# A two-layer graph kernel on eight cores: where the extra head's work and the main loop's first loads stand in the lead, and the tail's zero matmuls

## The chip, the cores and the metric

The program runs on all 8 cores of one Trainium2 chip, in one launch and with no communication between cores. The metric is the device time in microseconds (us) of the slowest core. Each core computes 16 of the 128 attention heads, and one more beside them (the "extra head"), since its share of the output rows reaches a little into the next core's heads.

## The reference

Two layers on 3327 nodes with 128 features and a weighted adjacency matrix `adj`; both add to `x`, after a layernorm and a relu.

```python
h = relu(layernorm(x)); x = x + relu(normalised(adj + I) @ h @ W0)      # layer 0
h = relu(layernorm(x))                                                   # layer 1, 128 heads of width 8
q, k, v = (h @ Wq.T, h @ Wk.T, h @ Wv.T), each reshaped to (128, n, 8)
a = softmax(einsum('dnh,dmh->dnm', q, k) * 128**-0.5 + adj + adj, axis=2)
x = x + einsum('dnm,dmh->dnh', a, v).reshape(n, 1024) @ Wo.T
```

The softmax runs over 3327 keys for each of 3327 queries of each head, and needs the maximum over the keys first.

## The kernel before, in words

**Stages.** A first stage computes layer 0 and the planes of q, k and v for the core's heads, and stores them to HBM. The second stage, over 80% of the time, is attention: a *sweep* that finds each query's maximum, and a *main loop* that computes the probabilities and their products with v. A last, short stage multiplies by `Wo`.

**The sweep** has 1352 units (`UNITS`), 52 (`XB`) for each block of 256 queries. A unit is one tile of 128 queries by 1024 keys of one head: TensorE writes scores into one of two PSUM tiles `X` (`maximum`, L618, two matmuls on two row groups, L646), VectorE adds `adj` and takes the maximum in one pass (`sweep`, L610). Of every 13 units one (the tenth, `ENDS`) handles four heads' last 256 keys; VectorE adds (L607) and GpSimd takes the maximum in halving steps (`max_end`, L569 to L577). `maximum` waits on `s_t`, which counts VectorE's finished units, so TensorE is at most two units ahead. `max_loads` (L502) issues on SyncE's queue the sweep's loads, each at its unit and after a wait on `s_t`: the tiles `adj_row` (three buffers, 512 KB each), `adj_end`, and the queries `mq`. The fourth `adj_row` tile is issued at unit 10 and first used by unit 26.

**The lead** is the first 76 units (`LEAD`), which run before the main loop starts. In it:

- SyncE issues the sweep's first loads, `extra_loads` (L794: the extra head's `qx`, `kx`, the 128 rows `adj0` of `adj`, and its values `vx` in runs of 32 bytes), then at once the main loop's first loads: five tiles `adj_key` of `adj` transposed (`keys_bias`, L874), `queries(0)`, and eight loads of values (`group_values`, runs of 32 bytes). Only then does it go through `max_loads` for the units 0 to 75.
- ScalarE issues eight loads of the keys `k_res` (`group_keys(act, 0, 0)`, L1055) as soon as the tile's constants are written.
- The extra head (one tile of 128 queries): seven score chunks, one a unit from unit 22 (`XU`; TensorE L839, VectorE L811), the maximum (L815, L817), one exponential over all keys (ScalarE, L821), and from unit 58 (`XV`) groups of four transposes (L850), each copied by ScalarE (L824) and followed, a unit later, by its four products with `vx` (L856). The transposes use the PSUM tiles `S[0]`, `S[1]`, the products `O`. Then ScalarE copies the result and stores it (L826, L828), and waits for that store (`s_xs`) before its first main-loop work.
- In unit 58 VectorE also negates rows of the first query block (L1091).
- From unit 64 TensorE issues two matmuls of a zero tile `warm` a unit (L639) ahead of the unit's own, later one, up to 110 units into the main loop.

**The main loop** is 1488 steps in cycles of 24, written out by hand: each step issues on TensorE, in this order, four probability-by-value matmuls for work 14 steps back (`b`, L1148), one half of a sweep unit (`x`), one score matmul (`0`, L1128), the unit's other half (`y`), and another score matmul (`1`):

```python
ORDER = ("bx0y1",) * 24
```

A job is 128 keys by one query block, for eight heads: eight score matmuls in turn into one of three PSUM tiles `S[b]`, each on top of the probabilities' bias, and each followed by ScalarE's exponential (L1047); the next score matmul into that tile waits for the exponential. Before a job, its `adj_key` tile is copied into `S[b]`: by ScalarE for the first 325 jobs (`turn`, L1062, copy at L1066), by VectorE for the last 39 (L1097). A job is four steps. The query blocks are 512 wide but for the first and the last of the 14, which are 256 wide; each block is 104 steps, the last one steps 1352 to 1455.

The sweep's last unit goes with step 1275. In the remaining 212 steps (the *tail*), `maximum` issues, in every second step, one matmul of the zero tile instead (L626):

```python
if u >= UNITS:
    if rg == 1:
        if u < UNITS + 2:
            pe.wait_ge(s_t, u - 1)

        for _ in range(u % 2):
            nc.tensor.matmul(X[u % 2][:, 1, :], warm[:, 0:P], warm[:], start=True, stop=True)
    return
```

Of the kernel before, what the change touches and what calls it, by code (L numbers as in the profile page):

```python
# [6 lines left out]
P = 128  # L7
# [3 lines left out]
def graph_layers_kernel(nc, n_nodes, n_heads_all, x_own, adj_own, adj, adj_keys, w0, wqkv, wo, ahead_behind, own_next, out):  # L11
# [15 lines left out]
    NT = (N + P - 1) // P  # L27
# [31 lines left out]
    LATER = (0, 0, 0)  # L59
# [55 lines left out]
    with ExitStack():  # L115
# [288 lines left out]
        with ExitStack() as shared:  # L404
# [213 lines left out]
            def maximum(pe, u, rg):  # L618

                if u >= UNITS:  # L620
                    if rg == 1:
                        if u < UNITS + 2:
                            pe.wait_ge(s_t, u - 1)

                        for _ in range(u % 2):
                            nc.tensor.matmul(X[u % 2][:, 1, :], warm[:, 0:P], warm[:], start=True, stop=True)  # L626
                    return
# [22 lines left out]
            with ExitStack() as c4:  # L650
# [131 lines left out]
                XU, XV = 22, LEAD - 18  # L782
# [47 lines left out]
                def extra_products(pe, u):  # L830
# [9 lines left out]
                    i = u - XV  # L840
                    if 0 <= i < len(TURNS):
                        a, m = TURNS[i]
                        if i == 0:
# [3 lines left out]
                        if i >= 2:  # L847
                            pe.wait_ge(s_xc, i - 1)
                        for b in range(m):
                            last = nc.tensor.transpose(S[i % 2][:, b * P:(b + 1) * P], scored[:, (a + b) * P:(a + b + 1) * P], ident[:])  # L850
                        last.then_inc(s_xt, 1)
                    if 1 <= i <= len(TURNS):
                        a, m = TURNS[i - 1]
                        pe.wait_ge(s_xc, i)
                        for t in range(a, a + m):
                            last = nc.tensor.matmul(O[0:H + 1, 0:P], vx[:, t, :], weightT[:, t, :], start=t == 0, stop=t == NT - 1)  # L856
                        if i == len(TURNS):
                            last.then_inc(s_xo, 1)

                with nc.Block() as block:  # L860
                    @block.sync
                    def _(sp):
# [110 lines left out]
                        for j in range(AK):  # L973
                            keys_bias(j)
                        wait(sp, s_set, 3)
                        queries(0)
                        wait(sp, s_vz, 3)
                        group_values(sp, 0, 0)
                        for u in range(LEAD):
                            max_loads(sp, u)  # L980
                        wait(sp, s_st, 64 * maxima_needed(0) + 64)
# [58 lines left out]
                    def _(act):  # L1040
# [12 lines left out]
                        for half in range(2):  # L1053
                            act.wait_ge(s_kz[half], 1)
                        group_keys(act, 0, 0)  # L1055
# [6 lines left out]
                        def turn(f):  # L1062
                            for late in range(2):
                                j, d = job_of(f - late)
# [258 lines left out]
```

## Time and profile before

| what | value |
|---|---|
| median of 3 runs | 2090.91 us (2088.04 to 2102.35) |
| profiled execution, its own time | 2092.85 us |
| its span on the slowest core (core 7) | 2091.1 us |
| spans of the eight cores | 2076.6 to 2091.1 us |
| busy share of the span | PE 89%, DVE 84%, ACT 80%, POOL 58% |

The span is from the first to the last instruction; 1.75 us of the execution lie outside it. Times in rows are microseconds from the span's start, on core 7 unless said otherwise. PE is TensorE, PEld its weight loads, DVE VectorE, ACT ScalarE, POOL GpSimd, SPq SyncE's DMA queue. "PEclk" or "granted clock" is a share of 2.4 GHz: 1.00 is 2.4 GHz and 0.50 is 1.2 GHz. In a row of instructions the time in brackets is the engine's idle time before it and what ended it.

### The profile page before, as it was taken

How to read it: one execution, taken by the hardware profiler on the slowest of the kernel's cores; microseconds unless marked ns; L12 is line 12 of the kernel's file. 1: busy time of each engine (PE TensorE's matmuls, PEld its weight loads, DVE VectorE, ACT ScalarE, POOL GpSimd, SP SyncE). 2: the span in 40 equal slices, each digit the busy share in tenths (PEclk: the TensorE clock that was granted, in tenths of full speed). 3: DMA queues.
4: the chain of work that ended last, by engine and by line, in shares of the span. 5: the costliest groups of instructions: out<-in, count | busy, mean ns of one | idle time of the engine just before them, and what ended most of it. 6: DMA issues, size and time to landing. Idle time of an engine off the chain costs nothing. (4 is left out here: it accounts for less than half of the span.)

```text
span 2091.1 us, 46918 instructions; the slowest of 8 cores (2076.6 to 2091.1 us)
## 1 busy us (share of the span) xinstructions
PE 1869.1 (89%) x18171; PEld 565.9 (27%) x18171; DVE 1764.6 (84%) x2914; ACT 1669.7 (80%) x3366; POOL 1218.8 (58%) x1889
## 2 busy tenths in 40 slices
PE   4345137999999999999999999999999999999998
PEld 3113002332222222222222222222222222222344
DVE  5775469999999999999999999999999999991112
ACT  3103001668999999999999999999999999999874
POOL 2220635676767677686776867777686767752000
PEclk9557558999999999999999999999999999999999
DMA  9994752734344443444554684343434434431211
GB/s 287 323 303 98 115 108 67 138 93 124 109 126 116 116 124 114 126 117 119 131 138 112 139 158 133 115 126 116 125 114 119 124 114 117 116 95 52 74 45 30
DMA packets 201879, 262.16 MB, mean 125 GB/s; under 512 B 95076, under 2 KB 133405, under 8 KB 198071
## 3 DMA queue, kind: packets, MB, share of 16 engines
q1 hardware_dynamic: 200669, 256.53, 45.8%
q10 hardware_dynamic: 986, 2.63, 0.7%
q8 instruction: 142, 2.33, 0.5%
q14 instruction: 82, 0.67, 0.1%
HBM read 250.83 MB, written 8.25 MB: 124 GB/s over the span
## 5 line engine op out<-in xcount | busy, mean ns | idle before, releaser
L1047 ACT ACTIVATE prob<-S 128x512 f32<-128x512 f32 (+1 forms) x2912 | 1431.3, 564 | 91.3 <-PE S L1128 79.1
L610 DVE CUSTOM_DVE_ANT_0 swept<-X,adj_row 128x1024 f16<-128x1024 f32 x1248 | 1459.7, 1220 | 51.5 <-PE X L646 23.4
L1148 PE MATMUL O<-prob,v_pad 128*32 128x256 f32 (+1 forms) x11648 | 885.4, 376 | 8.1 <-ACT o_sb L1075 8.1
L1128 PE MATMUL S<-q_blk,k_res 60*128 60x512 f16 (+1 forms) x2912 | 878.8, 368 | 1.8 <-issue 0.7
L646 PE MATMUL X<-mk,mq 40*128 40x512 f16 x2496 | 752.4, 392 | 74.3 <-DVE m_part L610 40.5
L569 POOL TENSOR_TENSOR sums<-sums 128x512 f32<-128x512 f32 (+4 forms) x520 | 315.4, 607 | 332.9 <-DVE sums L607 298.3
L571 POOL TENSOR_SCALAR sums<-sums 128x512 f32<-128x512 f32 (+4 forms) x520 | 364.1, 700 | 45.5
L1148 PEld LDWEIGHTS O<-prob,v_pad 128*32 128x32 f32 x11648 | 229.3, 108 | 479.5 <-issue 416.4
L574 POOL TENSOR_TENSOR sums<-sums 128x512 f32<-128x512 f32 (+3 forms) x416 | 289.2, 695 | 34.7
L646 PEld LDWEIGHTS X<-mk,mq 40*128 40x128 f16 x2496 | 148.2, 94 | 575.3 <-DVE m_part L610 350.6
L1128 PEld LDWEIGHTS S<-q_blk,k_res 60*128 60x128 f16 x2912 | 208.1, 93 | 167.6 <-ACT prob L1047 109.4
L1066 ACT ACTIVATE S<-adj_key 128x512 f32<-128x512 f32 (+1 forms) x322 | 188.9, 587 | 10.2
L1097 DVE COPY S<-adj_key 128x256 f32<-128x256 f32 (+1 forms) x39 | 20.2, 517 | 137.9 <-ACT prob L1047 137.9
L1008 POOL TENSOR_SCALAR q_blk<-q_blk 24x512 f16<-24x512 f16 (+1 forms) x91 | 130.8, 1437 | 7.8
L107 POOL MEMSET ident<- 128x128 f32 x3 | 0.6, 206 | 230.4 <-POOLq L860 175.1
L607 DVE TENSOR_TENSOR sums<-X,adj_end 128x1024 f32<-128x1024 f32 x104 | 127.0, 1221 | 7.9 <-PE X L644 6.6
L287 DVE TENSOR_REDUCE deg<-row 128x1 f32<-128x3328 f32 x26 | 94.1, 3620 | 34.9 <-DMA row<-in_adj_own 34.8
L371 PE MATMUL agg<-adj_win,hn 128*128 128x512 f32 x52 | 48.4, 1038 | 69.5 <-ACT hn L260 69.5
L610 DVE DVE_READ_ACCUMULATOR2_ANT m_part<- 128x1 f32 x1248 | 104.0, 83 | 0.0
L260 ACT ACTIVATE hn<-xs,h_bias,h_scale 128x128 f32<-128x128 f32 x26 | 12.6, 498 | 101.3 <-POOL h_bias L242 101.3
L644 PE MATMUL X<-mk_end,mq 40*128 40x256 f16 x416 | 63.2, 277 | 8.8 <-DMA mk_end<-k_planes 7.1
L639 PE MATMUL X<-warm 128*128 128x512 f16 x171 | 58.2, 386 | 4.8 <-DVE m_part L610 3.5
(108 smaller groups left out, 494.0 us busy)
## 6 DMA issues: line engine op xcount, KB each, us to landing
adj_row<-in_adj SPq DMA_DIRECT2D x156, 512.0 KB, 4.0
adj_key<-in_adj_keys SPq DMA_DIRECT2D x312, 256.0 KB, 3.6
row<-in_adj_own SPq DMA_DIRECT2D x26, 1664.0 KB, 11.8
adj_end<-in_adj SPq DMA_DIRECT2D x52, 128.0 KB, 2.8
adj_key<-in_adj_keys SPq DMA_DIRECT2D x52, 128.0 KB, 2.6
mq<-q_planes SPq DMA_DIRECT2D x52, 64.0 KB
mk<-k_planes SPq DMA_DIRECT2D x18, 128.0 KB
q_blk<-q_planes SPq DMA_DIRECT2D x36, 64.0 KB
```

Source lines behind the costliest of these rows:

```text
L287: nc.vector.reduce_sum(deg[:, t:t + 1], row[t % RB][:], AX.X).then_inc(s_deg, 1)
L569: nc.gpsimd.tensor_tensor(high, high, low, ALU.subtract).then_inc(s_lx, 1)
L571: nc.gpsimd.tensor_scalar(high, high, 0.0, None, ALU.max).then_inc(s_lx, 1)
L574: nc.gpsimd.tensor_tensor(low, low, high, ALU.add).then_inc(s_lh, 1)
L607: nc.vector.tensor_tensor(sums[i % 2][:], X[u % 2][:].rearrange("p a (b m) -> p (a b) m", m=LC), adj_end[t][:].unsqueeze(1).to_broadcast(( ...
L610: nc.vector.tensor_tensor_reduce(out=swept[u % 2][:], in0=X[u % 2][:], in1=adj_row[gi % 3][:].rearrange("p (a b) -> p a b", a=2), scale=1. ...
L646: done = nc.tensor.matmul(X[u % 2][:, rg, :], mq[x % 3][base:base + XR, d, t * P:(t + 1) * P], mk[c][base:base + XR, d, :], start=True, st ...
L1008: nc.gpsimd.tensor_scalar(rows, rows, -1.0, None, ALU.mult).then_inc(s_qn, 1)
L1047: nc.scalar.activation(prob[born(j, d // 4) % QR][:, d % 4, 0:w], S[b][:, 0:w], ACT.Exp, scale=2.0).then_inc(s_e[b], 1)
L1066: nc.scalar.activation(*bias_ready(act, j + 3), ACT.Copy).then_inc(s_b[j % 3], 1)
L1128: nc.tensor.matmul(S[b][:, 0:w], k_res[base:base + KR, d // 2, s * P:(s + 1) * P], q_blk[n % 2][base:base + KR, d // 2, 0:w], start=False, ...
L1148: done = nc.tensor.matmul(O[32 * d:32 * d + 32, cols], v_pad[:, s, 4 * q + d, :], prob[born(j, q) % QR][:, d, cols], start=first, stop=Tru ...
```

## The change

It has three parts. In the lead, the extra head's scores move from units 22 to 28 to units 34 to 40; its transposes are issued one a unit in units 46 to 71 and its products two a unit in units 62 to 74; the negation of the first query block stays at unit 58. SyncE goes through the sweep's loads right after `extra_loads`, and issues the main loop's first loads between them: the queries at unit 29, one `adj_key` tile a unit at units 37 to 41, one load of values a unit at units 46 to 53. ScalarE issues its eight key loads after VectorE has finished 12 units. In the tail, the 106 zero matmuls go. `LATER` was zero in all three places, so that taking it out changes no instruction.

```diff
             def maximum(pe, u, rg):
                 if u >= UNITS:
-                    if rg == 1:
-                        if u < UNITS + 2:
-                            pe.wait_ge(s_t, u - 1)
-                        for _ in range(u % 2):
-                            nc.tensor.matmul(X[u % 2][:, 1, :], warm[:, 0:P], warm[:], start=True, stop=True)
                     return
...
-                XU, XV = 22, LEAD - 18
+                XU, XV, XP, QN = LEAD - 42, LEAD - 30, LEAD - 14, LEAD - 18
...
-                    i = u - XV
-                    if 0 <= i < len(TURNS):
-                        a, m = TURNS[i]
-                        if i == 0:
+                    t = u - XV
+                    if 0 <= t < NT:
+                        i, b = divmod(t, 4)
+                        if t == 0:
                             pe.wait_ge(s_id, 2)
                             pe.wait_ge(s_xe, 1)
                             pe.wait_ge(s_xv, 16)
-                        if i >= 2:
+                        if i >= 2 and b == 0:
                             pe.wait_ge(s_xc, i - 1)
-                        for b in range(m):
-                            last = nc.tensor.transpose(S[i % 2][:, b * P:(b + 1) * P], scored[:, (a + b) * P:(a + b + 1) * P], ident[:])
-                        last.then_inc(s_xt, 1)
-                    if 1 <= i <= len(TURNS):
-                        a, m = TURNS[i - 1]
-                        pe.wait_ge(s_xc, i)
-                        for t in range(a, a + m):
+                        last = nc.tensor.transpose(S[i % 2][:, b * P:(b + 1) * P], scored[:, t * P:(t + 1) * P], ident[:])
+                        if b == TURNS[i][1] - 1:
+                            last.then_inc(s_xt, 1)
+                    for t in range(2 * (u - XP), 2 * (u - XP) + 2):
+                        if 0 <= t < NT:
+                            if t % 4 == 0:
+                                pe.wait_ge(s_xc, t // 4 + 1)
                             last = nc.tensor.matmul(O[0:H + 1, 0:P], vx[:, t, :], weightT[:, t, :], start=t == 0, stop=t == NT - 1)
-                        if i == len(TURNS):
-                            last.then_inc(s_xo, 1)
+                            if t == NT - 1:
+                                last.then_inc(s_xo, 1)
...
                         max_keys(sp, 0, 2)
                         extra_loads(sp)
-                        for j in range(AK):
-                            keys_bias(j)
-                        wait(sp, s_set, 3)
-                        queries(0)
-                        wait(sp, s_vz, 3)
-                        group_values(sp, 0, 0)
                         for u in range(LEAD):
                             max_loads(sp, u)
+                            if u == 29:
+                                wait(sp, s_set, 3)
+                                queries(0)
+                            if 37 <= u < 37 + AK:
+                                keys_bias(u - 37)
+                            if u == 46:
+                                wait(sp, s_vz, 3)
+                            if 46 <= u < 46 + GH:
+                                group_values(sp, 0, 0, [u - 46])
...
+                        act.wait_ge(s_t, 12)
                         group_keys(act, 0, 0)
...
                         def turn(f):
-                            for late in range(2):
-                                j, d = job_of(f - late)
-                                if d == GH - 1 and LATER[j % 3] == late and j + 3 < BIAS_MOVES:
-                                    nc.scalar.activation(*bias_ready(act, j + 3), ACT.Copy).then_inc(s_b[j % 3], 1)
+                            j, d = job_of(f)
+                            if d == GH - 1 and j + 3 < BIAS_MOVES:
+                                nc.scalar.activation(*bias_ready(act, j + 3), ACT.Copy).then_inc(s_b[j % 3], 1)
...
                         for u in range(UNITS):
-                            if u == XV:
+                            if u == QN:
                                 dve.wait_ge(s_qp[0], 128)
```

## Rows read from the trace of the kernel before

**Rows 1.** The spans of the fastest and the slowest core.
```profile
core 5: 2076.6 us, clock 0.939
core 7: 2091.1 us, clock 0.936
```

**Rows 2.** Timeline of PE: the matmuls that open the main loop, core 5, then core 7.
```profile
343.60 0.81 PE L1158 MATMUL S<-q_blk 64*128 64x512 f16 x3
...
357.27 0.81 PE L1158 MATMUL S<-q_blk 64*128 64x512 f16 x3
```

**Rows 3.** Timeline of SyncE's queue in the lead: start, duration, line, tile, number of loads.
```profile
258.37 0.47 SPq L801 DMA_DIRECT2D vx<-v_rows  x1
258.88 16.60 SPq L876 DMA_DIRECT2D adj_key<-in_adj_keys  x5
...
286.61 0.98 SPq L467 DMA_DIRECT2D adj_row<-in_adj  x1
```

**Rows 4.** The tile adj_key, 224 to 300 us: its five loads, from issue to landing.
```profile
DMA to landing us min/median/max: 2.4/2.7/16.6
```

**Rows 5.** Timeline of DVE in the lead.
```profile
241.10 1.22 DVE L610 CUSTOM_DVE_ANT_0 swept<-X,adj_row 128x1024 f16<-128x1024 f32 x1
...
242.25 1.22 DVE L610 CUSTOM_DVE_ANT_0 swept<-X,adj_row 128x1024 f16<-128x1024 f32 x1
...
293.04 1.22 DVE L610 CUSTOM_DVE_ANT_0 swept<-X,adj_row 128x1024 f16<-128x1024 f32 x1 [12.75 <-DMA adj_row<-in_adj]
...
331.58 1.43 DVE L1091 TENSOR_SCALAR q_blk<-q_blk 24x2048 f16<-24x2048 f16 x2
...
348.27 1.22 DVE L610 CUSTOM_DVE_ANT_0 swept<-X,adj_row 128x1024 f16<-128x1024 f32 x1
```

**Rows 6.** DMA view, 224 to 310 us, ScalarE's queue: packets, MB, share of 16 engines.
```profile
q10 hardware_dynamic: 536, 0.98, 9.1%
```

**Rows 7.** Timeline of PE in one unit of the extra head's dense part.
```profile
342.56 0.61 PE L639 MATMUL X<-warm 128*128 128x512 f16 x2
343.09 0.39 PE L646 MATMUL X<-mk,mq 40*128 40x512 f16 x2
343.41 0.44 PE L850 MATMUL S<-ident,scored 128*128 128x128 f32 x2
343.78 1.04 PE L856 MATMUL O<-weightT,vx 128*9 128x128 f32 x8
```

**Rows 8.** Windows: length, then busy us of PE, PEld, DVE, ACT, POOL; PEclk; DMA share; GB/s.
```profile
40.00:44.00 4.00, 3.06 (x26) 2.82 (x26) 3.62 (x1) 3.20 (x8) 0.20 (x1) 1.00 0.97 339
328.00:330.00 2.00, 1.22 (x4) 0.21 (x4) 2.00 (x5) 0.00 (x0) 1.67 (x5) 0.50 0.00 0
350.00:357.00 7.00, 5.63 (x27) 1.28 (x26) 7.00 (x13) 0.00 (x0) 0.00 (x0) 1.00 0.27 77
```

**Rows 9.** Timeline of the tail: at width 512, then a copy at width 256.
```profile
1925.32 0.39 PE L626 MATMUL X<-warm 128*128 128x512 f16 x1
1925.64 0.39 PE L1128 MATMUL S<-q_blk,k_res 60*128 60x512 f16 x2
1925.96 0.64 PE L1148 MATMUL O<-prob,v_pad 128*32 128x256 f32 x8
1926.06 2.06 ACT L1047 ACTIVATE prob<-S 128x512 f32<-128x512 f32 x4 [0.22 <-PE S L1128]
1927.18 0.69 DVE L1097 COPY S<-adj_key 128x512 f32<-128x512 f32 x1 [5.17 <-ACT prob L1047]
...
2055.17 0.43 DVE L1097 COPY S<-adj_key 128x256 f32<-128x256 f32 x1 [3.44 <-ACT prob L1047]
```

**Rows 10.** Groups by form, 1912 to 1972, then twice 1988 to 2062: busy, mean ns | idle.
```profile
L1047 ACT ACTIVATE prob<-S 128x512 f32<-128x512 f32 x106 | 55.0, 600 | 5.9 <-PE S L1128 5.9
...
L1047 ACT ACTIVATE prob<-S 128x256 f32<-128x256 f32 x180 | 55.3, 381 | 18.6 <-PE S L1128 18.6
L1128 PE MATMUL S<-q_blk,k_res 60*128 60x256 f16 x181 | 33.9, 280 | 0.0
```

More of the change, by code:

```diff
@@ L58, in graph_layers_kernel @@
     DEFER = 2
-    LATER = (0, 0, 0)
     WARM_UP, WARM_FROM, WARM_TO = -12, 14, 110
```

## The prediction, made before the changed kernel ran

> **What bounds the kernel now.** I read the cores first. The fastest and the slowest core differ by 14.5 us [rows 1], and that difference is there when the main loop opens: 357.27 against 343.60, 13.7 us [rows 2]. From there both need about 1733 us. The main loop therefore runs as long wherever it starts, and a microsecond taken out of the lead is a microsecond at the end.
>
> Next, the lead on VectorE. A sweep unit costs 1.145 us (two starts, 241.10 and 242.25, [rows 5]), and in most of the lead the units follow each other without a gap. There are two kinds of gaps: waits for first loads, of which 12.75 us for the fourth `adj_row` tile at unit 26 is the largest [rows 5], and the dense part of the extra head. SyncE's queue says why unit 26 waits. Behind `vx`, which is all 32-byte runs, five small `adj_key` loads take 16.6 us to be issued; the queries and values follow, and only at 286.61 does the queue reach the tile that unit 26 needs [rows 3].
>
> Last, the tail. Beside full-looking TensorE rows, ScalarE's exponentials fill 55.0 of 60 us at width 512 and 55.3 of 74 us at width 256, and what ends its idle time, 5.9 and 18.6 us, is the score matmul [rows 10]. In front of every second pair of those stands a zero matmul [rows 9]. So the tail is a loop of TensorE and ScalarE in which the zero matmul takes a place.
>
> **Part 1: the order of the loads.** Nothing is removed; the `adj_key`, query and value loads move behind the tile of unit 26, and with it the next two `adj_row` tiles and four query loads go out at once. What is late next? The tile now stands right behind `vx`, where the first `adj_key` tile stood. That one landed 16.6 after 258.88, at 275.5; the others landed 2.4 to 2.7 after issue [rows 4], so the queue accepted again at about 273.1. A tile of four times the size lands no sooner than 275.5; and 6.4 after issue, as it did before behind the values (286.61 to 293.04, [rows 3, 5]), would be 279.5. I take the middle, 277.5. Without any wait VectorE would be there at about 236.5 + 26 x 1.145 = 266.3, so the wait shrinks and does not go. Unit 26 starts 293.04 - 277.5 = 15.5 us earlier (13.5 to 17.5).
>
> ScalarE's eight key loads move from about 233 to after unit 11, near 250. They hold 0.98 MB and 9.1% of 16 engines' time in 86 us, 7.8 us [rows 6]. Up to `vx` the same work stands in front of the DMA engines in either order, only the order inside it changes, so I cost this at nothing; if it all came on top, it would be 7.8 us (a rival below). The wait for the last keys at unit 9 may shrink by as much, but it lies ahead of unit 26 and is swallowed there.
>
> The moved loads are late nowhere that I can find. Queries go out at unit 29 and are needed at 58; `adj_key` at 37 to 41, needed at 76; the values at 46 to 53, needed in the main loop's 15th step. Behind the values stands the `adj_row` tile of unit 54, which is used at unit 69, 17 us later.
>
> **Part 2: the extra head.** Its work is the same. Four of its seven chunks (0.6 us each on VectorE) were passed before unit 26 and now come after: 2.4 us back. Its dense part before: from the negation's start at 331.58 to the end of unit 66, 348.27, are 16.7 us [rows 5]; nine units are 10.3, the negation 1.4, the reduction and turn of the maxima 0.6; 4.4 are lost because TensorE could not keep up. After: a unit in 64 to 71 holds two zero matmuls (342.56 to 343.09, 0.53), its own pair (0.32), one transpose (half of 343.41 to 343.78, 0.19) and two products (half of 1.04, 0.52) [rows 7]: 1.56 us against 1.145, so 0.42 lost, 3.3 in eight units. Units 72 to 74 without transpose lose 0.22 each, 0.7. Units 62 and 63 come while the granted clock is still 0.50, as it was at 328 to 330 with the sweep's matmuls alone [rows 8]; their 1.03 would become up to 2.06 there, so they lose 0 to 0.9 each; I take 0.5, 1.0 together. Together 5.0, so 0.6 worse than before: spreading over units in which TensorE also has zero matmuls buys nothing. In units 46 to 61 the one transpose fits beside a pair, as TensorE is busy 1.22 of 2 us there [rows 8].
>
> The Trainium skill (TensorE: Matmul & The Clock Gate, Part 4: PE-mode transpose) says that transposes do not count as activity for the clock; this trace shows otherwise, 1.00 from 40 to 44 us, where TensorE ran 26 transposes and nothing else [rows 8]. By the page units 62 and 63 stay at half clock; by the row they may run at full clock already, and 1.0 us comes back.
>
> The last product now comes in unit 74, two units before the main loop. Behind it stand ScalarE's copy and the issue, 0.6 by estimate, and a landing of at least 2.4 us [rows 4], 3.0 in all; unit 75 and the zeroing matmuls (0.81, [rows 2]) hide 1.95. ScalarE, and behind it TensorE's first score, waits 1.0 us longer (0 to 2).
>
> Lead: 15.5 - 2.4 - 0.6 - 1.0 = 11.5 us gained.
>
> **Part 3: no zero matmuls.** Of the 106, the last 8 come after the last product and end nothing. A slot is 0.32 us (1925.32 to 1925.64, [rows 9]); what it gives depends on what ends next.
>
> - Width 512, VectorE copies (steps 1300 to 1351, 26 slots): a pair of steps takes 60 / 26 = 2.31. ScalarE needs 2.06 for its four exponentials [rows 9]. Once in two pairs a copy lies in a bank's chain: exponential 0.60 [rows 10], copy 0.69, score 0.39 [rows 9], three handovers of 0.05, 1.83 in all, while the two other banks give ScalarE work up to the third exponential, 3 x 0.515 = 1.55; 0.28 idle, 0.14 a pair. New pair 2.20; 26 x 0.11 = 2.9.
> - Steps 1276 to 1299 (12 slots), ScalarE copies too and has less idle time: 0.8.
> - Scores 256 wide, products still 512 wide (7 slots): TensorE stays the bound, the slot comes back nearly whole: 2.0.
> - Width 256 (45 slots): a pair takes 74 / 45 = 1.64. ScalarE needs 55.3 / 45 = 1.23; the copy's chain is 0.38 + 0.43 + 0.28 + 0.15 = 1.24 against 0.92 [rows 9, 10], 0.16 a pair: 1.40 with rounding up. The matmul queue is in order, so a score that waits for a copy also holds the products behind it; I price that at 0.04. 45 x 0.20 = 9.0.
> - The end, products alone: five slots that count, 1.6.
>
> Sum 16.3. Below, if the copies and the order hold the pairs where they are, only the two last kinds without ScalarE in them remain, 3.6; above, ScalarE's whole idle time goes (5.9 + 18.6, [rows 10]) and these 3.6, 28.
>
> **Sum.** 11.5 + 16.3 = 27.8 against the profiled execution's 2092.85: 2065.0. The median of the runs is 1.9 lower than that execution, less than the runs differ, so I leave it: 2065 us.
>
> **Rivals.**
>
> *The tail is held elsewhere.* The copies and the in-order queue keep the pairs at their length: 11.5 + 3.6 = 15.1, 2077.8. For it speaks that a copy's end at 1927.87 and the next scores at 1927.93 touch even now (start and 0.69, [rows 9]); against it, that only every second pair has a copy.
>
> *The key loads come on top.* The two queues share the engines and `vx` is thinned out while it is the last to wait for; unit 26 starts up to 7.8 us later, near 285.3: lead 3.7, sum 20.0, 2072.9.
>
> *No wait at unit 26.* The queue never fills up behind `vx`: unit 26 near 267, 10.5 us more, 2054.5. Against it: the queue was full from `vx` on before, and nothing ahead of it got less.
>
> *TensorE's clock falls in the tail: slower.* In the lead, where TensorE was busy 1.22 of 2 us, the granted clock was 0.50 [rows 8]; if it fell so in the thinner tail, all of TensorE's work there would double. A 512-wide pair holds twice 0.32 for scores and 0.57 for products (its 0.64 less the overlap with the next), 1.78 [rows 9]: 3.56, 1.25 more than now, in 45 pairs with the mixed ones; a 256-wide one at most 1.64 - 0.32 = 1.32: 2.64, 1.00 more, in 45. Up to 101 us, less the lead's 11.5: 2182. It decides when a quarter of the tail runs so (27.8 of 117). Against it: from 350 to 357 TensorE was busy 5.63 of 7 us, and 1.00 was granted throughout [rows 8]; the new pairs hold as much, 1.78 of 2.20 us. The Trainium skill (same page, "A second HAM failure mode: psum-queue depth-cycling") speaks against the change here: a TensorE that "micro-idles between MM groups frequently enough" sees its clock swing between its two levels. By that rule this rival would be the case, as the scores do cycle through three PSUM tiles; nothing in the trace bears it out.
>
> **How the numbers follow.** Forecast 0.56, by itself 2057 to 2075 (lead 8 to 14, tail 10 to 22); tail held elsewhere 0.14; keys on top 0.12; no wait 0.08; clock falls 0.06; nothing measurable, since gains are eaten by something unseen, 0.04. The range 2053 to 2080 leaves out the clock, nothing measurable, and edges. A measurement of this kernel tells about 1%, 21 us, from no change: faster means below 2070. Of the forecast about three quarters lie there, of the keys case a quarter, all of no wait: 0.42 + 0.03 + 0.08, and a little of the held tail, 0.55. Slower is the clock alone, 0.06.
>
> **What would show it.** Unit 26's wait below 12.75 us and its start near 277; the main loop's opening near 346 instead of 357.27, on every core some 8 to 14 earlier than its own; TensorE, not VectorE, ending the units 64 to 74. In the tail, pairs of 2.2 and 1.4 us, ScalarE nearly full at 512, PEclk 1.00. Wrong would be: an opening after 352, pairs above 2.28 and 1.6, or any window of the tail with a clock below 0.9.

## The result, and the profile after

The changed kernel takes 0.9861 of the time before (95% interval 0.9821 to 0.9902), which on the 2090 us of before is 29 us less (20 to 37); 27.8 were forecast. The ratio rests on two executions of the changed kernel: the profiled one at 2069.53 us, 23.3 less than that of before, and one at 2054.05, 35 less than the median of before, 2089.47. In the profiled one cores 0 to 3 ran the main loop at a lower granted clock and lost some 15 us in it (so did cores 4 to 7 in the profile of experiment 5 and, by 61 to 77 us, all cores in that of experiment 9), so what follows is read on core 7, whose clock is close to that of before [rows 1].

The cores, in the changed kernel:

```profile
core 2: 2067.7 us, clock 0.919
...
core 7: 2049.7 us, clock 0.938
```

Core 7 splits into five stretches. Each is the difference of two starts in the timelines: the sweep's first unit on VectorE, the matmul that opens the main loop [rows 2], the accumulator read of VectorE's last sweep unit, and ScalarE's last copy of a result.

| stretch on core 7, us | before | after | difference |
|---|---|---|---|
| start to the sweep's first unit | 236.52 | 229.22 | -7.3 |
| lead: from there to the opening of the main loop | 120.75 | 109.01 | -11.7 |
| main loop, to the last sweep unit | 1527.12 | 1526.58 | -0.5 |
| tail, to the last result copied | 184.69 | 162.74 | -22.0 |
| end | 22.02 | 22.15 | +0.1 |

The first row is not the change's: nothing ahead of the sweep was edited, and over all cores and kernels of this study this point lies between 224 and 238 us. The tail shrank alike on every core, from 184.6 to 184.7 us down to 162.7 to 162.8. The lead did not: per core it lost between 1.3 and 13.8 us, and its mean over the cores went from 118.3 to 110.1. The cores that gained least are 3 and 5, where unit 26 started only some 48 us after the first unit before, against 52 to 57 on the others.

The opening, which answers to [rows 2], in PE's timeline:

```profile
338.23 0.81 PE L1154 MATMUL S<-q_blk 64*128 64x512 f16 x3
```

It stood at 357.27. SyncE's queue, where the tile of unit 26 now stands right behind `vx`, for [rows 3]:

```profile
241.87 0.52 SPq L794 DMA_DIRECT2D vx<-v_rows  x1
242.43 22.78 SPq L466 DMA_DIRECT2D adj_row<-in_adj  x1
```

VectorE's timeline at unit 26, for [rows 5]:

```profile
269.10 1.23 DVE L609 CUSTOM_DVE_ANT_0 swept<-X,adj_row 128x1024 f16<-128x1024 f32 x1 [10.05 <-DMA adj_row<-in_adj]
```

Unit 26 starts 39.9 us after the first unit, where it was 56.5, and still waits 10.05 us for its tile. What else had stood in front of it shows in VectorE's groups from the first unit to unit 26. First before (the first row's idle time holds 5.84 us ahead of the first unit itself):

```profile
L610 DVE CUSTOM_DVE_ANT_0 swept<-X,adj_row 128x1024 f16<-128x1024 f32 x25 | 29.1, 1220 | 18.6 <-DMA adj_row<-in_adj 18.6
L811 DVE CUSTOM_DVE_ANT_0 scored<-S,adj 128x512 f32<-128x512 f32 x4 | 2.8, 688 | 5.2 <-PE S L839 5.2
L607 DVE TENSOR_TENSOR sums<-X,adj_end 128x1024 f32<-128x1024 f32 x2 | 2.4, 1223 | 6.2 <-PE X L644 6.2
```

and after (5.91 us ahead of the first unit):

```profile
L609 DVE CUSTOM_DVE_ANT_0 swept<-X,adj_row 128x1024 f16<-128x1024 f32 x25 | 28.9, 1221 | 16.0 <-DMA adj_row<-in_adj 16.0
L606 DVE TENSOR_TENSOR sums<-X,adj_end 128x1024 f32<-128x1024 f32 x2 | 2.4, 1221 | 0.0
```

Before there were three stalls, 6.2 at unit 9, 5.2 at the extra head's first scores and 12.75 at unit 26, 24.1 in all. After there is one of 10.05. That the first two vanished is not what brings unit 26 forward: in both kernels it starts when its tile lands, so whatever is saved ahead of that wait comes back in it. What moved is the landing, from 56.5 to 39.9 us after the first unit; experiments 3 and 4 show the two apart.

From unit 26 to the opening VectorE needs 69.1 us in place of 64.2. The same groups, before and then after:

```profile
L610 DVE CUSTOM_DVE_ANT_0 swept<-X,adj_row 128x1024 f16<-128x1024 f32 x45 | 52.7, 1220 | 16.3 <-DMA adj_row<-in_adj 12.7 <-PE X L646 3.5
...
L811 DVE CUSTOM_DVE_ANT_0 scored<-S,adj 128x512 f32<-128x512 f32 (+1 forms) x3 | 1.8, 597 | 0.0
```

```profile
L609 DVE CUSTOM_DVE_ANT_0 swept<-X,adj_row 128x1024 f16<-128x1024 f32 x45 | 53.2, 1221 | 15.6 <-DMA adj_row<-in_adj 10.1 <-PE X L639 5.5
...
L804 DVE CUSTOM_DVE_ANT_0 scored<-S,adj 128x512 f32<-128x512 f32 (+1 forms) x7 | 4.5, 648 | 0.0
```

Leave the idle time for `adj_row` aside, as it ends where the stretch begins. Four more score chunks cost 2.7 us and their four accumulator reads 0.3; the idle time that TensorE ends grows from 3.9 to 5.7, which includes 0.4 before and 0.2 after at the units of four heads' ends. On the mean of the cores unit 26 starts 13.2 us earlier after the first unit, and the stretch behind it is 5.1 longer: the 8.1 of the lead.

The tail, for [rows 9], in ScalarE's timeline at width 512:

```profile
1918.66 5.01 ACT L1043 ACTIVATE prob<-S 128x512 f32<-128x512 f32 x10 [0.23 <-PE S L1124]
```

Ten exponentials now run without a gap where four did. The groups by form for [rows 10], of 1892 to 1944 and then of 1960 to 2020 us:

```profile
L1043 ACT ACTIVATE prob<-S 128x512 f32<-128x512 f32 x98 | 49.5, 598 | 2.7 <-PE S L1124 2.7
...
L1043 ACT ACTIVATE prob<-S 128x256 f32<-128x256 f32 x175 | 54.6, 381 | 6.0 <-PE S L1124 2.3
```

ScalarE's idle time fell from 5.9 of 60 us to 2.7 of 52, and from 18.6 of 74 to 6.0 of 60, of which TensorE's scores end 2.3 (the rest are short gaps that the profile puts down to nothing): it is nearly full in both parts now. The first and last copies of each width give the pairs' length, in VectorE's timeline:

```profile
1891.96 0.69 DVE L1093 COPY S<-adj_key 128x512 f32<-128x512 f32 x1 [16.34 <-ACT prob L1043]
...
1943.01 0.69 DVE L1093 COPY S<-adj_key 128x512 f32<-128x512 f32 x1 [4.54 <-ACT prob L1043]
...
1960.50 0.43 DVE L1093 COPY S<-adj_key 128x256 f32<-128x256 f32 x1 [1.50 <-ACT prob L1043]
...
2018.44 0.43 DVE L1093 COPY S<-adj_key 128x256 f32<-128x256 f32 x1 [1.06 <-ACT prob L1043]
```

24 pairs at 512 take 51.05 us, 2.13 each, and 42 at 256 take 57.94, 1.38 each; the same copies of before give 2.29 and 1.64. The clock, in windows of the tail (columns as in [rows 8]):

```profile
1892.00:1944.00 52.00, 48.59 (x490) 15.40 (x482) 8.99 (x13) 49.27 (x98) 0.00 (x0) 1.00 0.27 69
...
1960.00:2020.00 60.00, 57.79 (x873) 25.54 (x870) 13.36 (x26) 54.22 (x175) 0.00 (x0) 1.00 0.15 44
```

### The profile page after: what moved, and what is told of

The parts are those of the page before. It is cut to its first block and busy times, and to the rows that moved or that the text cites. A ratio compares the mean times of both kernels' runs of the same rounds, so it can differ in the third digit from the quotient of the medians.

```text
span 2067.7 us, 46705 instructions; the slowest of 8 cores (2045.6 to 2067.7 us)
## 1 busy us (share of the span) xinstructions
PE 1867.2 (90%) x18065; PEld 559.4 (27%) x18065; DVE 1772.6 (86%) x2914; ACT 1671.8 (81%) x3366; POOL 1222.0 (59%) x1889
## 5 line engine op out<-in xcount | busy, mean ns | idle before, releaser
L1144 PE MATMUL O<-prob,v_pad 128*32 128x256 f32 (+1 forms) x11648 | 896.9, 380 | 8.1 <-ACT o_sb L1071 8.0
L639 PE MATMUL X<-mk,mq 40*128 40x512 f16 x2496 | 763.9, 398 | 69.9 <-DVE m_part L609 36.2
```

What stands on the lines that cost most here:

```text
L639: done = nc.tensor.matmul(X[u % 2][:, rg, :], mq[x % 3][base:base + XR, d, t * P:(t + 1) * P], mk[c][base:base + XR, d, :], start=True, st ...
L1144: done = nc.tensor.matmul(O[32 * d:32 * d + 32, cols], v_pad[:, s, 4 * q + d, :], prob[born(j, q) % QR][:, d, cols], start=first, stop=Tru ...
```

## The experiments

Leads and tails below are means over the eight cores of one profiled execution, taken as in the table above; ratios are to the kernel before.

**1. The tail alone.** The kernel before, without its tail's zero matmuls.

```diff
                 if u >= UNITS:
-                    if rg == 1:
...
                     return
```

> The kernel before without the 106 zero matmuls, nothing else. Theory: the tail's loop is TensorE and ScalarE alone, and what the slot gives back does not depend on the lead. From the last sweep unit to the last copy of the output tile 162.7 us as in the changed kernel, against 184.7 before; from the first sweep unit to the main loop's opening 113 to 122 us on the eight cores, as before; ratio to before near 0.989 (22 us). Rival: part of the 22 us comes from something that the lead's new order brings along, then the tail stays above 168 us. Rival: without zero matmuls the granted clock falls in the tail when its start is not as in the changed kernel, then windows of the tail below 0.9.

Measured: ratio 0.9891 (0.9876 to 0.9907), 2066.2 us median; tail 162.78, lead 120.56. All 22 us of the tail come from this edit, whatever stands in the lead, and the granted clock is 1.00 throughout, as core 7's window over the tail shows (columns as in [rows 8]):

```profile
1865.00:2030.00 165.00, 157.02 (x1868) 56.65 (x1868) 34.83 (x62) 154.52 (x379) 17.73 (x31) 1.00 0.21 59
```

**2. A zero matmul in every step.** The changed kernel, with twice the zero matmuls of the kernel before.

```diff
                 if u >= UNITS:
+                    if rg == 1:
+                        if u < UNITS + 2:
+                            pe.wait_ge(s_t, u - 1)
+                        nc.tensor.matmul(X[u % 2][:, 1, :], warm[:, 0:P], warm[:], start=True, stop=True)
                     return
```

> The changed kernel with one zero matmul in every step of the tail, twice as many as the kernel before had. Theory (TensorE's order sets the tail, each zero matmul costs the slot it takes): from 162.7 us without and 184.7 with 106, the tail goes to 207 or more with 212; a pair at width 256 takes 1.65 + 0.32, about 1.97, one at 512 about 2.6. Rival (the zero matmul cost through one place alone, and ScalarE or the copies hide the second): the tail stays under 195. The granted clock is 1.00 in the tail by both.

Measured: tail 199.85, between the two, so neither number held. 106 zero matmuls cost 22.0 us, the next 106 only 15.2. In pairs (24 between the copies at 512): 2.13, 2.29 and 2.43 without, with one and with two, so 0.16 and 0.14; at 256 1.38, 1.64 and 1.79, so 0.26 and 0.15. The timeline shows why at 256; at 512 it was not taken apart. TensorE's in the kernel before, one zero matmul in two steps:

```profile
2010.10 0.43 PE L1148 MATMUL O<-prob,v_pad 128*32 128x128 f32 x8
2010.46 0.39 PE L626 MATMUL X<-warm 128*128 128x512 f16 x1
2010.78 0.28 PE L1128 MATMUL S<-q_blk,k_res 60*128 60x256 f16 x2
2010.99 0.42 PE L1148 MATMUL O<-prob,v_pad 128*32 128x128 f32 x8
...
2011.35 0.47 PE L1128 MATMUL S<-q_blk,k_res 60*128 60x256 f16 x2
2011.75 0.43 PE L1148 MATMUL O<-prob,v_pad 128*32 128x128 f32 x8
```

and with one in each step:

```profile
2010.60 0.42 PE L1148 MATMUL O<-prob,v_pad 128*32 128x128 f32 x8
2010.96 0.39 PE L623 MATMUL X<-warm 128*128 128x512 f16 x1
2011.28 0.28 PE L1128 MATMUL S<-q_blk,k_res 60*128 60x256 f16 x2
2011.49 0.42 PE L1148 MATMUL O<-prob,v_pad 128*32 128x128 f32 x8
```

From products to products, a step with a zero matmul takes 0.89 in either kernel, and one without takes 0.76 (2010.99 to 2011.75), where its two scores last 0.47 instead of 0.28: the second of them waits. A second zero matmul fills part of that waiting, 0.13 instead of 0.32. Here a slot's length is thus an upper end, and at 256 the price depends on whether TensorE already waits in that step.

**3. The order of SyncE's loads alone.** The kernel before, with the main loop's first loads between the sweep's.

```diff
                         extra_loads(sp)
-                        for j in range(AK):
-                            keys_bias(j)
...
-                        group_values(sp, 0, 0)
                         for u in range(LEAD):
                             max_loads(sp, u)
+                            if u == 29:
...
```

> The kernel before with SyncE's new order of the lead's loads alone: ScalarE's key loads stay early, the extra head stays at units 22 and 58 in groups of four, the zero matmuls stay. Theory: the order of SyncE's queue is the whole of the lead's gain; unit 26 starts about 40 us after the first unit (47.8 to 57.0 before, 39.3 to 41.7 in the changed kernel), and the lead, 118.3 on the mean of the cores, falls to 106 to 110, ratio near 0.995. Rival: the gain of unit 26 comes from the key loads that left the early part; then unit 26 stays above 45 us and the lead above 114. Rival: the extra head, which waits at unit 22 for rows behind which the new tile stands, gives the time back, lead above 114 with unit 26 near 40.

Measured: ratio 0.9942 (0.9925 to 0.996); lead 108.70, tail 184.69. The order of the loads alone does at least as much for the lead as the whole change, 110.1. VectorE's groups from the first unit to 300 us show the three stalls of before without the largest (the 6.2 of the first row lie ahead of the first unit):

```profile
L610 DVE CUSTOM_DVE_ANT_0 swept<-X,adj_row 128x1024 f16<-128x1024 f32 x47 | 54.7, 1220 | 6.2 <-DMA adj_row<-in_adj 6.2
L607 DVE TENSOR_TENSOR sums<-X,adj_end 128x1024 f32<-128x1024 f32 x4 | 4.9, 1221 | 5.8 <-PE X L644 5.8
L811 DVE CUSTOM_DVE_ANT_0 scored<-S,adj 128x512 f32<-128x512 f32 (+1 forms) x7 | 4.5, 649 | 4.7 <-PE S L839 4.7
```

Unit 26 waits for nothing here, on any core. On core 7 its tile is issued at 249.22 and lands 17.8 later, 40.1 us after the first unit, as in the changed kernel (39.9); VectorE, held up by the other two stalls, comes to it only at 42.8. So the order of SyncE's loads is what brought the tile. What the change does beside it lets unit 26 start 3.0 us earlier (3.7 in the mean, 44.0 against 40.3) and makes the stretch from there to the opening 5.2 longer (64.7 against 69.9).

**4. ScalarE's key loads early.** The changed kernel without ScalarE's new wait.

```diff
-                        act.wait_ge(s_t, 12)
                         group_keys(act, 0, 0)
```

> The changed kernel without ScalarE's wait for 12 units: the eight key loads go out some 10 us earlier again. Theory (as in the prediction, the same work stands ahead of the DMA engines either way): unit 9 waits some us for its keys again, unit 26 still starts about 40 us after the first unit, the lead stays at 109 to 112. Rival: the keys, now among the loads ahead of unit 26's tile, are what keeps it waiting in the changed kernel; then unit 26 comes 4 to 8 us earlier (32 to 36) and the lead is 102 to 106.

Measured: unit 26 starts 40.9 to 43.0 us after the first unit, and the lead is 111.39. On core 7 unit 9 stalls again, for 5.6 us, and unit 26 then waits 5.4, 11.0 together against 10.05. The move of the keys is worth about 1 us by these two executions, and what it saves at unit 9 comes back at unit 26, as the tile lands when it lands. The Trainium skill says (DMA: Bandwidth & Descriptors, "Issuing engines are not separate DMA queues") that loads of ScalarE and SyncE run on the same 16 engines and interleave there; this agrees, as the tile lands 40.9 us after the first unit with the keys early and 39.9 with the keys late.

**5. The spread alone.** The kernel before, with the new places of the extra head's work only (`extra_products` and the negation's unit as in the change).

```diff
-                XU, XV = 22, LEAD - 18
+                XU, XV, XP, QN = LEAD - 42, LEAD - 30, LEAD - 14, LEAD - 18
...
```

> The kernel before with the new places of the extra head's work alone: scores from unit 34, one transpose a unit from 46, two products a unit from 62; loads and zero matmuls as before. Theory (the spread buys nothing, it only moves score chunks from under the wait for the fourth adj_row tile to behind it): unit 26 starts 55 to 58 us after the first unit as before, the mean lead is 120.6 (before with its loads) plus 2 to 4, so 122.5 to 124.5; tail 184.7. Rival (one transpose a unit hides beside the sweep and takes the dense part away): mean lead 118 or less.

Measured: ratio 1.0018 (0.9999 to 1.0036); lead 125.49, some 5 us longer than with the tail's edit alone (120.56) and above the range given. The theory's direction holds, and the rival falls. The chunks left the time in which VectorE waits for unit 26 anyway: the tile comes when it did (53 to 59 us after the first unit), and VectorE waits 18 to 23 us for it instead of 10 to 13.

**6. The extra head's loads later.** The changed kernel, with `extra_loads` after unit 20's loads, behind the tile of unit 26.

```diff
-                        extra_loads(sp)
                         for u in range(LEAD):
                             max_loads(sp, u)
+                            if u == 20:
+                                extra_loads(sp)
```

> The changed kernel with the extra head's loads, the 32-byte runs of vx among them, moved from ahead of the sweep's loads to behind those of unit 19. Theory: the 10 us that unit 26 still waits are vx in front of its tile (24.5 us from issue to landing); with the tile ahead of it unit 26 starts at 30 to 31 us without a wait, vx lands before unit 46, the lead falls from 110 to about 100 and the time by about 10 us against the changed kernel. Rival: vx holds up the queue wherever it stands, and another tile is late instead (unit 43's, or the extra head's rows at unit 34); then a wait of 5 us or more shows there and the lead stays above 106.

Measured: ratio 0.9808 (0.9791 to 0.9826), 2049.3 us median; unit 26 starts 30 to 37 us after the first unit, and the lead is 103.09, not the 100 expected: unit 26 still waits on seven of the eight cores. It is faster than the kernel before; against the changed kernel the intervals of the two ratios just touch, and the lead is 7.0 us shorter. Five loads had moved, so three more runs took them apart.

**7. Only `vx` later.** The changed kernel; `extra_loads` stays, but for its last load.

```diff
...
                             max_loads(sp, u)
+                            if u == 20:
+                                wait(sp, s_vx, 1)
+                                sp.dma_start(vx[:, :, 0:H], v_heads[:, :, HEADS, :]).then_inc(s_xv, 16)
```

> The changed kernel with the load of vx alone moved behind the loads of unit 20; qx, kx and the 128 rows of adj stay at their place ahead of the fourth adj_row tile. Theory (the 32-byte runs of vx are what holds the queue in front of that tile): unit 26 starts as in the kernel with all of the extra head's loads there, 30 to 37 us after the first unit, and the mean lead is 101 to 105. Rival (it is the bytes of all five loads in front of the tile, the 128 rows of adj above all): unit 26 stays at 38 to 41 and the lead at 108 to 111.

Measured: ratio 0.9846 (0.9831 to 0.9861); unit 26 at 38.5 to 42.3 us, lead 109.66. The theory fell, and with it the reason that the prediction gave for where the tile lands. SyncE's queue, and the view of the tile from 240 to 250 us:

```profile
244.25 0.48 SPq L466 DMA_DIRECT2D adj_row<-in_adj  x1
```

```profile
DMA to landing us min/median/max: 27.1/27.1/27.1
```

The tile's load is now issued in 0.48 us and not in 22.78, yet it lands 27.1 us after its issue, where it took 26.6. A load that takes long to be issued is not one that lands late: both show the same backlog. The 16 DMA engines have been full since before the tile, in the changed kernel and here; windows from 225 to 260 us, the second last column the DMA share:

```profile
225.00:260.00 35.00, 16.84 (x60) 2.95 (x60) 29.82 (x50) 0.24 (x1) 32.02 (x25) 0.50 1.11 166
```

```profile
225.00:260.00 35.00, 15.63 (x56) 2.76 (x56) 29.32 (x50) 2.57 (x1) 32.40 (x24) 0.50 1.08 161
```

**8. Only the 128 rows of `adj` later**, the largest load ahead of the tile by far.

```diff
-                    sp.dma_start(adj0[:], adj[0:P, :]).then_inc(s_xi, 16)
...
                             max_loads(sp, u)
+                            if u == 20:
+                                sp.dma_start(adj0[:], adj[0:P, :]).then_inc(s_xi, 16)
```

> The changed kernel with the extra head's 128 rows of adj alone (1664 KB in one load) moved behind the loads of unit 20; qx, kx and vx stay ahead of the fourth adj_row tile. Theory, formed after vx fell (all 16 DMA engines are full from 225 to 260 us, and the tile lands when the bytes issued before it are through; these rows are the most of them): unit 26 starts 31 to 37 us after the first unit, mean lead 101 to 106. Rival (no single load does it, only all five together, or vx and these rows are each enough to hold the tile): unit 26 stays at 38 to 42, lead 108 to 111.

Measured: one run at 2049.8 us; unit 26 at 34.0 to 36.5 us after the first unit on seven cores and 39.4 on one, lead 104.50. The tile's issue is held up again, 17.7 us behind `vx`, and it lands 21.7 after issue on core 7. So these 1664 KB are most of what held the tile, 5.6 of the 7.0 us by which experiment 6 shortened the lead, read from one execution each.

**9. `vx` later still**, with the other four of `extra_loads` after unit 20.

```diff
...
                             max_loads(sp, u)
+                            if u == 20:
+                                extra_loads(sp)
+                            if u == 30:
+                                wait(sp, s_vx, 1)
+                                sp.dma_start(vx[:, :, 0:H], v_heads[:, :, HEADS, :]).then_inc(s_xv, 16)
```

> The changed kernel with qx, kx and the 128 rows of adj behind the loads of unit 20, and vx behind those of unit 30. Theory (bytes decide, vx holds only what is issued behind it, and nothing behind it is urgent): the lead as with all five at unit 20, 102 to 104.5. Rival (vx, with its 3328 runs of 32 bytes, also shares the engines with the rows of adj, so the extra head's first score chunk waits for it): the wait of 2.24 us at that chunk goes and the lead is 101 or less.

Measured: ratio 0.9799 (0.9761 to 0.9838), not told apart from 0.9808. The lead in its profile is 104.21, but on four of the cores the clock was at 1.00 only 16 to 20 us after the opening, so it is not set against the others. The extra head's first scores still wait there, 2.05 us on core 7 and 2.35 on core 0. The rival is not borne out.

**10. No zero matmuls in the lead.** The changed kernel, without the two a unit from unit 64 to the main loop.

```diff
-    WARM_UP, WARM_FROM, WARM_TO = -12, 14, 110
+    WARM_UP, WARM_FROM, WARM_TO = 0, 14, 110
```

> The changed kernel without the two zero matmuls a unit in units 64 to 75 of the lead; those of the main loop's first 110 units stay. Theory (TensorE sets units 64 to 74 because the zero matmuls stand in the same units as the spread transposes and products): each unit gets 0.53 us of TensorE back, VectorE's idle time of 5.7 us there goes to under 2, and the mean lead falls from 110.1 us to 105 to 107.5, with main loop (1526 to 1528) and tail (162.7) unchanged. Rival (these zero matmuls are what lifts the granted clock to 1.00 before the main loop opens): the clock stays at 0.50 in units 64 to 75, where products and transposes then take twice as long, the lead is not shorter than 110, and the main loop opens at 0.50 and gains 2 us or more.

Measured: ratio 0.9877 (0.9861 to 0.9892), lead 111.22, main loop 1526.9 to 1534.4. The theory fell. The rival holds for the lead, and for the main loop on five of the eight cores, where it is over 2 us longer. Windows of this kernel:

```profile
300.00:310.00 10.00, 8.92 (x29) 2.51 (x27) 10.00 (x18) 1.19 (x2) 6.25 (x6) 0.50 0.64 87
320.00:340.00 20.00, 20.00 (x77) 6.94 (x76) 13.80 (x24) 1.58 (x3) 9.71 (x16) 0.50 0.17 46
340.00:360.00 20.00, 20.00 (x63) 3.52 (x61) 14.03 (x22) 4.62 (x13) 9.52 (x15) 0.50 0.57 109
```

and of the changed kernel:

```profile
300.00:310.00 10.00, 8.93 (x27) 2.50 (x25) 10.00 (x18) 1.51 (x3) 8.91 (x14) 0.50 0.48 80
310.00:320.00 10.00, 7.91 (x29) 2.46 (x29) 8.73 (x16) 0.60 (x1) 4.84 (x9) 0.50 0.25 72
320.00:325.00 5.00, 5.00 (x26) 1.83 (x24) 3.31 (x6) 0.60 (x1) 4.50 (x7) 0.85 0.01 1
325.00:330.00 5.00, 5.00 (x29) 1.92 (x29) 3.62 (x7) 0.47 (x1) 2.04 (x7) 1.00 0.14 15
```

With the zero matmuls the clock is up soon after unit 64; without them TensorE is busy all the time from 320 to 360 us and stays at 0.50 on core 7. There and on cores 1, 3 and 5 it comes up at 361 to 363 us, on the other four at 340 to 345, about when the main loop opens. So in the lead of the changed kernel they take 0.53 us a unit and give it back through the clock. In the tail, where the clock is 1.00 with them and without, they only took.

**11. The groups back, with the loads of experiment 6.** `extra_products` as before, with the transposes and products in groups of four from unit 58; the scores stay at unit 34.

```diff
-                XU, XV, XP, QN = LEAD - 42, LEAD - 30, LEAD - 14, LEAD - 18
+                XU, XV, QN = LEAD - 42, LEAD - 18, LEAD - 18
...
```

> The changed kernel with the extra head's loads behind those of unit 20, and with its transposes and products in groups of four from unit 58 again, as before; the scores stay at unit 34. Theory (the spread costs: from unit 26 to the main loop's opening the kernel before took 64.25 us, the changed one 69.1, of which 2.4 are the moved score chunks and the rest the spread): the lead is 1.5 to 2.5 us shorter than with the spread, 100.6 to 101.6 in the mean. Rival (what is longer after unit 26 comes from the chunks and their neighbours alone, and the groups, at half clock from unit 58, are no cheaper): lead 102.5 to 105. Main loop 1526 to 1529 and tail 162.8 by both.

Measured: ratio 0.9787 (0.9756 to 0.9819), 2047.5 us median; lead 101.47, in the theory's range. From unit 26 to the opening, the six cores on which unit 26 waits take 67.8 us in the mean, and with the spread (experiment 6, seven such cores) 69.3; the cores of either kernel differ by 3 us or more among themselves, so this supports the theory and no more. In whole times the two are not told apart, but this kernel has the lowest median of the study.

## Why, step by step

**The sum came out close in part by luck.** Forecast were 11.5 us from the lead and 16.3 from the tail. Core 7 gave 11.7 and 22.0, 33.7 together. The mean lead gave 8.1, so that on the mean of the cores two errors partly cancel, 30.1 against 27.8. And the two executions behind the measured 29 us were 20 and 35 us below the median of before. The stated sign that every core would open 8 to 14 us earlier failed: the openings are 2.7 to 19.0 us earlier. The two ends are cores 5 and 7, the fastest and the slowest of before [rows 1], and on core 7 7.3 of the 19.0 lie ahead of the sweep.

**Part 1, unit 26.** 15.5 were forecast, 16.6 measured on core 7 and 13.2 in the mean. That the order of SyncE's loads brings the tile earlier is shown (experiment 3), but the step that gave the time was wrong: "The tile now stands right behind `vx`", whose runs would hold the queue. Experiment 7 took `vx` away and the tile landed no sooner; experiment 8 took the rows of `adj` away and it did. What these runs put in its place is a backlog: loads that have been issued and not yet moved. The kernel before shows the same sign behind [rows 4] and the 16.60 of [rows 3], a DMA share of 0.90 from 258 to 275 us. The prediction read a queue's issue time as the cause, and it hit the number by luck, because it took a time that the backlog had made. That the keys cost nothing held, and so did what it said of the stall at unit 9, that a gain there is swallowed at unit 26 (experiment 4). The wait that shrinks and does not go held for the whole change; with the loads' order alone it goes (experiment 3).

**Part 2, the extra head.** Forecast was a loss of 2.4 + 0.6 + 1.0 = 4.0, of which the first two lie between unit 26 and the opening. There 4.9 came in place of 3.0 (5.1 in the mean): 3.0 for the chunks (0.77 each with its accumulator read, not 0.6) and 1.8, not 0.6, for the dense part. The direction, "buys nothing", held in experiments 5 and 11. The 1.0 for ScalarE's wait for the store was too much:

```profile
337.86 0.29 ACTq L821 DMA_DIRECT2D out_planes<-ox  x1
339.25 1.00 ACT L1057 ACTIVATE S<-adj_key 128x256 f32<-128x256 f32 x3 [1.42 <-DMA out_planes<-ox]
```

From the opening to this copy are 1.02 us, against 0.85 before: 0.17. The store landed about 1.4 us after its issue, below the 2.4 that was borrowed from a load [rows 4].

Of the clock in this part, the row from 300 to 310 us shows which of the two weighed cases came: sweep pairs and one transpose a unit hold TensorE busy 8.93 of 10 us, and it stays 0.50. The dense part's loss is largest where the clock is only about to rise: units 64 and 65 wait 1.63 and 0.88 us, those up to 74 then 0.17 to 0.54. The prediction had 0.42 for each of 64 to 71, and put the half clock's price on units 62 and 63, which wait 0.09 at most. By the Trainium skill (TensorE: Matmul & The Clock Gate, Part 4: PE-mode transpose) transposes do not count as activity, and that row of the lead agrees. The first stage of the kernel before does not. There 26 transposes and nothing else ran on TensorE from 33.81 to 38.53 us, and the clock came back while they ran:

```profile
34.00:37.00 3.00, 3.00 (x17) 3.00 (x17) 3.00 (x1) 1.80 (x3) 0.00 (x0) 0.53 1.02 311
37.00:38.00 1.00, 1.00 (x8) 1.00 (x8) 0.41 (x1) 0.68 (x2) 0.42 (x2) 0.71 0.90 266
38.00:39.00 1.00, 0.54 (x5) 0.30 (x3) 0.00 (x0) 1.00 (x3) 0.75 (x3) 1.00 1.00 306
```

So transposes alone can have the clock rise, and one a unit beside the sweep's pairs did not. What tells the two apart was not tested.

The spread also has a price in clock that the prediction does not have. In the kernel before, the groups of four transposes with their products start at 331.00 us, and the clock is up from 335 us on, well ahead of the first zero matmul at 342.56 [rows 7] (columns as in [rows 8]):

```profile
332.00:334.00 2.00, 2.00 (x9) 1.07 (x9) 1.94 (x3) 0.86 (x2) 0.39 (x1) 0.50 0.00 0
335.00:337.00 2.00, 2.00 (x17) 1.26 (x18) 1.85 (x5) 0.60 (x1) 0.00 (x0) 1.00 0.38 49
```

So it is on every core of the four kernels with groups of four (before, experiments 1, 3 and 11): the clock rises 6.4 to 8.2 us ahead of the first zero matmul. With the spread, where zero matmuls stand in the lead, it rises only after the first of them. How much of the dense part's loss this is was not taken apart.

**Part 3, the tail.** The mechanism held: zero matmul out, ScalarE becomes nearly full, clock unmoved. The mis-sized term is the price of a slot. Read between VectorE's copies:

| part of the tail, us | forecast | measured |
|---|---|---|
| last sweep unit to first copy | 0.8 | 1.9 |
| width 512, 26 pairs (24 measured) | 2.9 | 4.2 |
| mixed | 2.0 | 1.7 |
| width 256 | 9.0 | 11.0 |
| after the last copy | 1.6 | 3.1 |

The measured rows are cut at copies, so that of width 256 holds 42 pairs, and the four to five behind the last copy are in the last row. The forecast's slots add up to 103, not 106, and ten zero matmuls, not eight, follow the last product.

At 512 the prediction kept 0.28 us idle for each copy's chain and got pairs of 2.20; they are 2.13. At 256 it added 0.04 a pair for scores that hold products behind them, and rounded up; pairs are 1.38, not 1.40 and 0.04 more. Both allowances were too large. At 512 ScalarE's work covers the copies' chains now, as ten exponentials follow each other without a gap; at 256 this was not taken apart.

**The rivals.** The held tail, the keys on top and the falling clock are out: pairs, experiment 4 and the 1.00 of every tail window speak against them. By the Trainium skill (TensorE: Matmul & The Clock Gate, "A second HAM failure mode: psum-queue depth-cycling") the clock would have swung here; the rows show no swing. "No wait at unit 26" is out for the change as made. Its reason, a queue that doesn't fill up behind `vx`, was wrong too; experiment 6 came near it by moving the bytes, with no wait on one core and 0.2 to 7.2 us on the others.

**What stays open.** Why unit 26 still waits up to 7.2 us on some cores in experiment 6 was not taken apart, nor why the lead differs by some us between cores of one execution, nor what in the mix of the lead keeps the clock at 0.50. That ScalarE holds the tail's pairs now is read from its idle time; no run changed its work.

## What to carry to other kernels

When a first load lands late, look at the DMA share in front of it before its queue: with the engines full, what counts is the bytes issued ahead of it, and a large load that is needed later belongs behind it. When one stall is the target, list the others upstream and what hides in it: a stall ahead of a wait that stays costs nothing of its own (experiment 4), and work moved out of such a wait costs its full length (experiment 5). A filler matmul is worth what the clock does with it in that stretch; where the clock was up without it, it cost 0.14 to 0.26 us a pair here for a slot of 0.32, less where the step already waited.

## What had not been expected

In experiment 10 TensorE was busy from 320 to 360 us without a gap at a granted clock of 0.50, with sweep pairs, transposes, products and the main loop's first steps; in the changed kernel two zero matmuls a unit had it at 1.00 by 325. And 166 GB/s kept the 16 DMA engines at a share of 1.11 from 225 to 260 us, while the same core moved 339 GB/s at 0.97 in an earlier stretch of the kernel before [rows 8]: how full the engines are and how much they move are two readings, and why they differ here was not tested.
